# Norms and value copies of the fourth layer's projections on ScalarE, first layer's masks loaded earlier

## The chip, the core and the metric

The kernel runs on one core of a Trainium2 chip. The metric is device time in microseconds (us) from one launch to its end, as the median of several runs. The engines of the core work in parallel and wait for each other by semaphores only: TensorE (PE, matmuls and transposes, with its weight loads as PEld), VectorE (DVE), ScalarE (ACT), GpSimd (POOL), and SyncE (SP), which here issues nearly all DMA transfers. Each engine takes its own instructions strictly in the order in which the program lists them.

## The reference

Four transformer layers run one after the other on x of 4 x 1024 tokens with 128 features, in float32. Each layer adds an attention to x and then a feed-forward part, both on a layer norm of x. Two of the eight parts matter here. The first layer's attention is causal with 16 heads of width 8. The fourth layer's attention has two cosine score maps per head:

```python
def _layernorm(x, axis=-1, eps=1e-05):
    m = jnp.mean(x, axis=axis, keepdims=True)
    v = jnp.var(x, axis=axis, keepdims=True)
    return (x - m) / jnp.sqrt(v + eps)
# first layer
scores = jnp.einsum('bthd,bshd->bhts', q, k) / math.sqrt(dk)
scores = jnp.where(causal_mask, -jnp.inf, scores)
attn = jax.nn.softmax(scores, axis=-1)
# fourth layer
q = (x @ Wq.T).reshape(b, n, H, 2, DH).transpose(0, 2, 3, 1, 4)
k = (x @ Wk.T).reshape(b, n, H, 2, DH).transpose(0, 2, 3, 1, 4)
v = (x @ Wv.T).reshape(b, n, H, 2 * DH).transpose(0, 2, 1, 3)
L1 = jnp.einsum('bhnd,bhmd->bhnm', _l2norm(q1), _l2norm(k1)) * cos_scale
L2 = jnp.einsum('bhnd,bhmd->bhnm', _l2norm(q2), _l2norm(k2)) * cos_scale
...
x = x + _L3_attn_ref(_layernorm(x, axis=-1), ...)
```

So the fourth layer's projections take the norm of x, multiply it with three weights, and bring each group of 8 columns of q and k to unit length.

## The kernel before

The 4096 tokens lie as 32 tiles of 128, four tiles to a chunk of 512, eight chunks in all (CHUNKS). Each stage of a layer is a block of the program in which every engine has its own list of instructions; between blocks all engines meet at a barrier. No scheduler reorders anything: the order on an engine is the order in which its function (`_(act)`, `_(dve)` and so on) calls the steps.

**The first layer's front.** `project` ("p0") computes q, k and v chunk by chunk and SP stores them to DRAM scratch. From chunk 3 on, after a chunk's stores, SP also calls `load_early` of `NarrowOperands`, which issues the first loads of q and k for the attention that follows. When SP has seen its last stores land, the block ends at a barrier. Then `narrow_attention` ("a0") starts: SP first issues three mask loads (line 1140: ident2, mask_b2, mask_wide), then rows of ones (line 1144) and more operands. TensorE (`te.wait_ge(masks_loaded, 48)`) and VectorE wait for all three masks before their first score slot (lines 1181 and 1340). The names in the trace have digits left out: a_ident is ident2, a_mask_b is mask_b2, and p_ and a_ stand for any layer's projections and attention.

**The fourth layer's projections.** `project_cosine` ("p3") works through the eight chunks, one chunk per round of about 10 us. For one chunk:

- `norm` (VectorE, line 1788): four instructions, one per tile, subtract the mean and multiply by 1/deviation, into xn.
- `turn_rows` (TensorE) transposes xn, `take` (ScalarE, line 1715) copies it out of PSUM as xnT, `products` (TensorE) multiplies it with Wq and Wk into nat_ps.
- `squares` (ScalarE, line 1723) squares both products, `sums` (VectorE, line 1796) adds them in groups of 8 and clamps, `roots` (ScalarE, line 1730) takes the square root, `units` (VectorE, lines 1804 to 1817) takes the reciprocal, refines it and scales q and k.
- `turn_units` (TensorE) transposes the unit vectors; then three items (q times a scale, k, q times a gain) are each split into three bfloat16 parts: `high` (ScalarE, lines 1739 and 1741), `remainder` (VectorE, lines 1837 and 1840), `middle` (ScalarE, line 1747) and the last part on GpSimd (line 1777). SP stores them.
- `values` (TensorE) multiplies xnT with Wv into the one bank v_ps, and `values_out` (VectorE, line 1827) copies it into vpad, spread to 16 of every 32 columns.

In the round of chunk c, ScalarE runs squares(c+1), high of item 0, take(c+2), high of item 1, middle 0, roots(c+1), high 2, middle 1, middle 2. VectorE runs sums(c+1), remainder 0, norm(c+3), remainder 1, units(c+1), remainder 2, values_out(c+1). The norms of chunks 0 to 2 and values_out(0) come ahead of the rounds. So norm(c+3) occurs in the first five rounds only.

Of the kernel before, what the change touches and what calls it, by code (L numbers as in the profile page):

```python
# [1045 lines left out]
class NarrowOperands:  # L1046


    def __init__(self, nc, ctx, name, shape, qs, ks, vs):
# [10 lines left out]
        self.qs, self.ks, self.vs = qs, ks, vs  # L1060

    def load_qk(self, sp, u, parts=range(len(PAIR_PARTS))):
# [13 lines left out]
    def load_early(self, sp, c):  # L1076

        self.load_qk(sp, 0, range(2 * (c - 3), min(2 * (c - 2), len(PAIR_PARTS))))


def narrow_attention(nc, name, shape, operands, scale, ctx_nat, consts, floor=None, fills=None, soft=None):
# [4 lines left out]
    with ExitStack() as ctx:  # L1086
# [6 lines left out]
        def sem(n):  # L1093
            return nc.alloc_semaphore(f"{name}_{n}")

        ident = consts["ident"]
        ident2, mask_b2 = (sb(n, [P, 2, P], BF16) for n in ("ident2", "mask_b2"))
        mask_wide = sb("mask_wide", [P, CH])
        R, NB = GROUPS, 4
# [12 lines left out]

        ones_loaded, masks_loaded, preset = sem("ones_loaded"), sem("masks_loaded"), sem("preset")
        max_loaded = [sem(f"max_loaded{i}") for i in range(R)]
# [13 lines left out]
        def _(sp):  # L1128
# [8 lines left out]

            if shape.causal:
                for n, tile in (("ident2", ident2), ("mask_b2", mask_b2), ("mask_wide", mask_wide)):
                    sp.dma_start(tile[:], consts[n]).then_inc(masks_loaded, 16)  # L1140
            for i in range(R):
# [454 lines left out]
def project_cosine(nc, name, src, mv, rstd, wq, wk, wv, factors, ql, qd, ks, vs, ident, operands):  # L1596

    ITEMS, RING, GROUP = 3, 6, 8
    groups = CH // GROUP
    with ExitStack() as ctx:  # L1600
# [10 lines left out]
        xn = [sb(f"xn{i}", [P, CH]) for i in range(3)]  # L1611
        xnT = [sb(f"xnT{i}", [P, CH]) for i in range(3)]
# [11 lines left out]
             "loaded", "xn_done", "xT_ready", "xT_done", "nat_ready", "sq_done", "ss_done", "root_done", "step",  # L1624
             "unit_done", "unitT_ready", "hi_done", "rem_done", "mid_done", "lo_done", "v_ready", "v_done", "v_preset"))
        stored = [sem(f"stored{i}") for i in range(RING)]
        v_stored = [sem(f"v_stored{i}") for i in range(2)]
# [27 lines left out]
        def _(te):  # L1655
            def turn_rows(c):

                te.wait_ge(xn_done, c + 1)
# [50 lines left out]
        def _(act):  # L1709
# [34 lines left out]
            def middle(n):  # L1744

                act.wait_ge(rem_done, n + 1)
                nc.scalar.activation(parts[n % RING][:, 1, :], rem[n % RING][:], ACT.Copy).then_inc(mid_done, 1)

            take(0)
            squares(0)  # L1750
            take(1)
            roots(0)
            for c in range(CHUNKS):
                if c + 1 < CHUNKS:
                    squares(c + 1)
                high(ITEMS * c)
                if c + 2 < CHUNKS:
                    take(c + 2)
                high(ITEMS * c + 1)
                middle(ITEMS * c)  # L1760
                if c + 1 < CHUNKS:
# [19 lines left out]
        def _(dve):  # L1781
            def norm(c):

                if c >= 3:
                    dve.wait_ge(xT_ready, c - 2)
# [35 lines left out]

            def values_out(c):

                dve.wait_ge(v_ready, c + 1)
                if c >= 2:
                    dve.wait_ge(v_stored[c % 2], c // 2 * 16)
                nc.vector.tensor_copy(vpad[c % 2][:, :, :, 0:16], v_ps[:].rearrange("p (t h v) -> p t h v", t=CPT, v=16)) \
                    .then_inc(v_done, 1)

            def remainder(n):  # L1830
# [12 lines left out]

            for c in range(3):
                norm(c)
            sums(0)
            units(0)
            dve.wait_ge(v_preset, 4)
            values_out(0)
            for c in range(CHUNKS):  # L1850
                if c + 1 < CHUNKS:
                    sums(c + 1)
                remainder(ITEMS * c)
                if c + 3 < CHUNKS:
                    norm(c + 3)
                remainder(ITEMS * c + 1)
                if c + 1 < CHUNKS:
                    units(c + 1)
                remainder(ITEMS * c + 2)
                if c + 1 < CHUNKS:  # L1860
                    values_out(c + 1)

# [1206 lines left out]
def four_layers(nc, a, out):  # L3069

    with ExitStack() as ctx:
# [28 lines left out]
        with cleared_semaphores(nc):  # L3100
            with ExitStack() as inner:
                shape = NarrowShape(True)
                operands = NarrowOperands(nc, inner, "a0", shape, scratch[0], scratch[1], scratch_v)
                project(nc, "p0", x, mv, rstd, a["L0_Wq"], a["L0_Wk"], a["L0_Wv"], scratch[0], scratch[1], scratch_v, ident,
# [8 lines left out]
        with cleared_semaphores(nc):  # L3113
            with ExitStack() as inner:
                shape = NarrowShape(False)
                operands = NarrowOperands(nc, inner, "a1", shape, scratch[0], scratch[1], scratch_v)
# [119 lines left out]
```

## Time and profile before

| what | value |
|---|---|
| median of 3 runs | 3596.66 us (3596.16 to 3596.76) |
| the profiled execution: its own time, its span | 3575.11 us, 3573.2 us |
| PE, DVE, ACT, POOL busy | 2981.4, 2616.7, 2150.4, 451.6 us (83, 73, 60, 13% of the span) |
| mean granted TensorE clock | 0.924 |
| first layer's attention starts at | 66.05 us, after the barrier |
| fourth layer's projections | from 2529.14 us to the barrier before 2624.36 us |

The span runs from the first to the last instruction of one profiled execution; its own time is 1.9 us longer. A row of the timeline gives the start, the length in us, the engine, the line in the kernel, the operation and its tiles, the count, and in brackets how long the engine sat idle before it and who released it. Lengths of neighbouring instructions on one engine can overlap a little, so the distance from start to start is what one costs its engine. Busy shares over the whole span say little about a stage of 95 us, so the stages are read by their own stretches.

### The profile page before, as it was taken

To read this page: it belongs to the slowest core of one execution; us is meant where nothing else is said; L and a number is where in the kernel's file an instruction comes from. 1 tells how busy PE (TensorE), PEld (TensorE's weight loads), DVE (VectorE), ACT (ScalarE), POOL (GpSimd) and SP (SyncE) were. 2 spreads that over 40 slices of the span, in tenths; PEclk is the share of its full clock that TensorE was granted. 3 is DMA by queue.
4 is the path that set the end of the run, shared out by engine and by line. 5 is a ranking of instruction groups with operands and counts; after the bars stand their busy time and mean duration, and the time that the engine had idled before them with its cause. 6 is when DMAs were issued, how large, how long until landed. Compare 5 with 4: busy or idle time off the path is not lost. (4 is left out here: it accounts for less than half of the span.)

```text
span 3573.2 us, 51682 instructions
## 1 busy us (share of the span) xinstructions
PE 2981.4 (83%) x18320; PEld 1203.9 (34%) x18320; DVE 2616.7 (73%) x6042; ACT 2150.4 (60%) x2740; POOL 451.6 (13%) x633
## 2 busy tenths in 40 slices
PE   5999997896999999985799998967469988889836
PEld 2333333443122222223355555545322222222214
DVE  6999973666999999946566666640868888888821
ACT  2566673323377777773355555522369999899822
POOL 2000001333000000000000000014220011102023
PEclk7899998997799999997899999978779999999968
DMA  4443202343211111000000000011362222221102
GB/s 146 58 106 62 33 13 48 64 80 112 30 27 27 22 22 22 12 3 3 31 1 1 1 7 7 1 54 50 106 140 33 33 33 39 27 30 23 53 24 74
DMA packets 172975, 148.27 MB, mean 41 GB/s; under 512 B 79672, under 2 KB 130632, under 8 KB 172720
## 3 DMA queue, kind: packets, MB, share of 16 engines
q1 hardware_dynamic: 168624, 137.21, 19.2%
q0 software_dynamic: 4096, 7.78, 0.7%
q8 instruction: 145, 2.38, 0.3%
q14 instruction: 110, 0.90, 0.1%
HBM read 95.13 MB, written 49.68 MB: 41 GB/s over the span
## 5 line engine op out<-in xcount | busy, mean ns | idle before, releaser
L1321 ACT ACTIVATE a_probs<-a_scores 128x1024 f32<-128x1024 f32 (+3 forms) x896 | 791.5, 932 | 374.1 <-PE a_scores L1203 233.9
L1344 DVE TENSOR_REDUCE a_part_max<-a_slot_ps 128x1 f32<-128x512 f32 x1280 | 798.6, 684 | 30.9 <-PE a_slot_ps L1181 29.6
L2341 DVE TENSOR_TENSOR a_probs<-a_logit_ps,a_gate 128x1024 f32<-128x1024 f32 x512 | 602.4, 1219 | 98.8 <-ACT a_gate L2200 97.5
L1181 PE MATMUL a_slot_ps<-a_k_op,a_q_op 48*128 48x512 bf16 (+3 forms) x1792 | 579.1, 380 | 95.6 <-DMA a_mask_wide<-in_mask_wide 17.9
L2205 ACT ACTIVATE a_probs<-a_probs 128x2048 f32<-128x2048 f32 x256 | 488.1, 1907 | 7.7 <-DVE a_probs L2341 7.6
L1203 PE MATMUL a_scores<-a_q_op,a_k_op 51*128 51x512 bf16 (+3 forms) x1792 | 452.4, 361 | 7.1 <-ACT a_probs L1321 6.1
L1223 PE MATMUL a_o_ps<-a_probs,a_v_op 128*32 128x512 f32 (+3 forms) x3584 | 437.9, 561 | 1.2 <-ACT a_o_sb L1308 0.6
L1181 PEld LDWEIGHTS a_slot_ps<-a_k_op,a_q_op 48*128 48x128 bf16 x1792 | 150.2, 94 | 697.5 <-DVE a_part_max L1344 469.2
L2106 PE MATMUL a_logit_ps<-space 96*128 96x512 bf16 x1024 | 303.3, 387 | 71.2 <-DVE a_probs L2341 62.4
L2200 ACT ACTIVATE a_gate<-a_diff_ps 128x1024 f32<-128x1024 f32 x256 | 261.6, 1022 | 55.2 <-PE a_diff_ps L2106 47.5
L2119 PE MATMUL a_o_ps<-a_probs,a_v_op 128*32 128x512 f32 x2048 | 274.0, 607 | 7.0 <-DVE a_o_sb L2334 3.1
L1340 DVE CUSTOM_DVE_ANT_0 a_slot_ps<-a_slot_ps,a_mask_wide 128x128 f32<-128x128 f32 (+3 forms) x512 | 237.0, 516 | 5.1 <-PE a_slot_ps L1181 4.1
L757 ACT ACTIVATE a_turned_sb<-a_turn_ps 128x512 f32<-128x512 f32 x192 | 93.6, 488 | 208.0 <-PE a_turn_ps L632 207.8
L747 ACT ACTIVATE space<-space,a_lows 128x128 f32<-128x128 f32 (+7 forms) x256 | 195.2, 767 | 4.0 <-DVE a_lows L841 4.0
L632 PE MATMUL a_turn_ps<-ident_sb,space 128*128 128x128 f32 x1152 | 167.1, 277 | 22.7 <-DVE a_turned_sb L852 18.0
L852 DVE COPY a_turned_sb<-a_turn_ps 128x512 f32<-128x512 f32 x192 | 106.6, 555 | 95.6 <-PE a_turn_ps L632 95.1
L2106 PE MATMUL a_diff_ps<-space 96*128 96x512 bf16 x512 | 157.1, 389 | 15.1 <-DMA a_v_op<-scratch_v 15.1
L841 DVE CUSTOM_DVE_ANT_0 space<-a_score_ps,a_mask 128x512 f32<-128x512 f32 (+3 forms) x256 | 138.7, 587 | 37.3 <-PE a_score_ps L619 37.2
L2106 PEld LDWEIGHTS a_logit_ps<-space 96*128 96x128 bf16 x1024 | 77.0, 98 | 263.9 <-DVE a_probs L2341 219.4
L632 PEld LDWEIGHTS a_turn_ps<-ident_sb,space 128*128 128x128 f32 x1152 | 132.6, 141 | 70.1 <-issue 32.1
L619 PE MATMUL a_score_ps<-a_kT,a_qT 64*128 64x512 f32 (+3 forms) x768 | 152.3, 516 | 1.1 <-DVE a_lows L841 1.0
L646 PE MATMUL a_o_ps<-a_turned_sb,a_v 128*64 128x512 f32 (+3 forms) x768 | 149.9, 512 | 0.0
(400 smaller groups left out, 3758.3 us busy)
## 6 DMA issues: line engine op xcount, KB each, us to landing
e_coef<-coef_dram SPq DMA_DIRECT2D x16, 1024.0 KB, 9.9
a_q_op<-scratch_q SPq DMA_DIRECT2D x384, 32.0 KB
a_k_op<-scratch_k SPq DMA_DIRECT2D x384, 32.0 KB
scratch_q<-p_parts SPq DMA_DIRECT2D x24, 384.0 KB, 3.4
scratch_k<-p_parts SPq DMA_DIRECT2D x24, 384.0 KB, 3.4
space<-scratch_k SPq DMA_DIRECT2D x192, 32.0 KB
space<-scratch_g SPq DMA_DIRECT2D x192, 32.0 KB
space<-scratch_q SPq DMA_DIRECT2D x192, 32.0 KB
```

Source lines behind the costliest of these rows:

```text
L632: mm = nc.tensor.transpose(turn_ps[j][:, t * P:(t + 1) * P], rows_of(u, h, t)[0][:, j, kb * P:(kb + 1) * P], ident[:])
L1181: nc.tensor.matmul(out[:, 0:width], q_op[g][r0:r0 + MAX_ROW, e, qt * P:(qt + 1) * P], k_op[g][r0:r0 + MAX_ROW, e, kh * CH:kh * CH + width] ...
L1203: return nc.tensor.matmul(scores[e][:, jj, off:CH], k_op[g][r0:r1, e, kb * P:(kb + 1) * P], q_op[g][r0:r1, e, hq * CH + off:(hq + 1) * CH] ...
L1223: mm = nc.tensor.matmul(o_ps[32 * j:32 * (j + 1), off:CH], v_op[g][:, kb, 32 * j:32 * (j + 1)], probs[(u * S + n) % NB][:, j, off:CH], sta ...
L1321: nc.scalar.activation(probs[gs % NB][:, 2 * e:2 * e + 2, off:CH], scores[e][:, :, off:CH], ACT.Exp, scale=scale).then_inc(probs_done, 1)
L1340: nc.vector.tensor_tensor_reduce(out=slot[:, 0:w], in0=slot[:, 0:w], in1=mask_wide[:, CH - w:CH], scale=1.0, scalar=-3e38, op0=ALU.add, op ...
L1344: nc.vector.tensor_reduce(part_max[u % 2][:, kh, col:col + 1], slot[:, 0:w], axis=AX.X, op=ALU.max).then_inc(slot_done, 1)
L2106: mm = nc.tensor.matmul(out[:, j, :], ops[g][0][:, j, kb * P:(kb + 1) * P], q[:, j, hq * CH:(hq + 1) * CH], start=True, stop=True)
L2119: mm = nc.tensor.matmul(o_ps[c0:c0 + 32, :], v_op[g][:, kb, j * 32:(j + 1) * 32], probs[gs % 4][:, m, j, :], start=kb == 0, stop=kb == KB - 1)
L2200: nc.scalar.activation(gate[gs % 2][:], diff_ps[:], ACT.Tanh).then_inc(gate_done, 1)
L2205: nc.scalar.activation(tile[:], tile[:], ACT.Exp).then_inc(exp_done, 1)
L2341: nc.vector.tensor_tensor(probs[gs % 4][:, m, :, :], logit_ps[m][:], gate[gs % 2][:], op) \
```

## The change

Three things change.

1. **Norms.** The norms of chunks 3 to 7 leave VectorE. ScalarE does them as four activations per chunk with the function Identity, with scale = 1/deviation and bias = shift, both one number per partition, where shift = -mean/deviation. Shift is computed once by one new VectorE instruction behind norm(0). On ScalarE norm(c+3) stands between middle 0 and roots(c+1). TensorE waits for them on a semaphore of their own (xn_later).
2. **Value copies.** All eight `values_out` leave VectorE. ScalarE runs values_out(c) as a Copy activation at the head of the round of chunk c, ahead of squares(c+1).
3. **Masks.** The three mask tiles and their semaphore belong to `NarrowOperands` now. SP issues their loads in `load_early` at chunk 3 of the first layer's projections, ahead of the first q and k loads, in place of after the barrier.

The core of the diff:

```diff
     def load_early(self, sp, c):
+        if self.causal and c == 3:
+            for n, tile in (("ident2", self.ident2), ("mask_b2", self.mask_b2), ("mask_wide", self.mask_wide)):
+                sp.dma_start(tile[:], self.consts[n]).then_inc(self.masks_loaded, 16)
         self.load_qk(sp, 0, range(2 * (c - 3), min(2 * (c - 2), len(PAIR_PARTS))))
...
-            if shape.causal:
-                for n, tile in (("ident2", ident2), ("mask_b2", mask_b2), ("mask_wide", mask_wide)):
-                    sp.dma_start(tile[:], consts[n]).then_inc(masks_loaded, 16)
...
+            def norm(c):
+                act.wait_ge(shift_done, 1)
+                act.wait_ge(xT_ready, c - 2)
+                for t in range(CPT):
+                    tile = c * CPT + t
+                    ins = nc.scalar.activation(xn[c % 3][:, t * D:(t + 1) * D], src[:, tile * D:(tile + 1) * D], ACT.Identity,
+                                               bias=shift[:, tile:tile + 1], scale=rstd[:, tile:tile + 1])
+                ins.then_inc(xn_later, 1)
...
+            act.wait_ge(v_preset, 4)
             for c in range(CHUNKS):
+                values_out(c)
                 if c + 1 < CHUNKS:
                     squares(c + 1)
...
                 middle(ITEMS * c)
+                if c + EARLY < CHUNKS:
+                    norm(c + EARLY)
                 if c + 1 < CHUNKS:
                     roots(c + 1)
...
-            for c in range(3):
+            norm(0)
+            nc.vector.scalar_tensor_tensor(out=shift[:], in0=mv[:, :, 0], scalar=-1.0, in1=rstd[:], op0=ALU.mult, op1=ALU.mult) \
+                .then_inc(shift_done, 1)
+            for c in range(1, EARLY):
                 norm(c)
...
                 remainder(ITEMS * c)
-                if c + 3 < CHUNKS:
-                    norm(c + 3)
                 remainder(ITEMS * c + 1)
                 if c + 1 < CHUNKS:
                     units(c + 1)
                 remainder(ITEMS * c + 2)
-                if c + 1 < CHUNKS:
-                    values_out(c + 1)
```

ScalarE's list, one round of the fourth layer's projections, in the kernel before:

```order
L1747 ACTIVATE p_parts<-p_rem 128x512 x2
L1723 ACTIVATE p_square<-p_nat_ps 128x512 x2
L1741 ACTIVATE p_parts<-p_unit_ps,factors 128x512
L1715 ACTIVATE p_xnT<-p_x_ps 128x512
L1739 ACTIVATE p_parts<-p_unit_ps 128x512
L1747 ACTIVATE p_parts<-p_rem 128x512
L1730 ACTIVATE p_root<-p_ss 128x128
L1741 ACTIVATE p_parts<-p_unit_ps,factors 128x512
L1747 ACTIVATE p_parts<-p_rem 128x512 x2
```

The same place in the changed kernel (p_vpad is the value copy, p_xn the norm):

```order
L1754 ACTIVATE p_parts<-p_rem 128x512 x2
L1771 ACTIVATE p_vpad<-p_v_ps 128x32x16
L1730 ACTIVATE p_square<-p_nat_ps 128x512 x2
L1748 ACTIVATE p_parts<-p_unit_ps,factors 128x512
L1722 ACTIVATE p_xnT<-p_x_ps 128x512
L1746 ACTIVATE p_parts<-p_unit_ps 128x512
L1754 ACTIVATE p_parts<-p_rem 128x512
L1762 ACTIVATE p_xn<-x_sb,p_shift,rstd 128x128 x4
L1737 ACTIVATE p_root<-p_ss 128x128
L1748 ACTIVATE p_parts<-p_unit_ps,factors 128x512
L1754 ACTIVATE p_parts<-p_rem 128x512 x2
```

The value copy has come in between the middle parts and the squares, and the four norm instructions between a middle part and the root; the rest keeps its order.

VectorE's list from the end of one round into the next, in the kernel before (p_rem is a remainder, p_ss the sums):

```order
L1817 TENSOR_TENSOR p_unit<-p_nat_ps,p_root 128x512 x2
L1840 SCALAR_TENSOR_TENSOR p_rem<-p_unit_ps,factors,p_parts 128x512
L1827 COPY p_vpad<-p_v_ps 128x32x16
L1796 TENSOR_REDUCE p_ss<-p_square 128x64 x2
L1799 TENSOR_SCALAR p_ss<-p_ss 128x128
L1840 SCALAR_TENSOR_TENSOR p_rem<-p_unit_ps,factors,p_parts 128x512
L1788 TENSOR_SCALAR p_xn<-x_sb,mv,rstd 128x128 x4
L1837 TENSOR_TENSOR p_rem<-p_unit_ps,p_parts 128x512
L1804 RECIPROCAL p_root<-p_root 128x128
```

And in the changed kernel:

```order
L1844 TENSOR_TENSOR p_unit<-p_nat_ps,p_root 128x512 x2
L1859 SCALAR_TENSOR_TENSOR p_rem<-p_unit_ps,factors,p_parts 128x512
L1823 TENSOR_REDUCE p_ss<-p_square 128x64 x2
L1826 TENSOR_SCALAR p_ss<-p_ss 128x128
L1859 SCALAR_TENSOR_TENSOR p_rem<-p_unit_ps,factors,p_parts 128x512
L1856 TENSOR_TENSOR p_rem<-p_unit_ps,p_parts 128x512
L1831 RECIPROCAL p_root<-p_root 128x128
```

The copy to p_vpad ahead of the sums and the four norms between two remainders are gone.

SyncE's list at chunk 3 of the first layer's projections, in the changed kernel:

```order
L169 DMA scratch_q<-p_parts 128x3x512
L169 DMA scratch_k<-p_parts 128x3x512
L172 DMA scratch_v<-p_v_sb 128x512
L1084 DMA a_ident<-in_ident 128x256
L1084 DMA a_mask_b<-in_mask_b 128x256
L1084 DMA a_mask_wide<-in_mask_wide 128x512
L1074 DMA a_q_op<-scratch_q 8x2x1024
L1074 DMA a_k_op<-scratch_k 8x2x1024
```

And at the barrier (the branches) between the first layer's projections and its attention, in the kernel before:

```order
L169 DMA scratch_q<-p_parts 128x3x512
L169 DMA scratch_k<-p_parts 128x3x512
L172 DMA scratch_v<-p_v_sb 128x512
L123 UNCONDITIONAL_BRANCH
L1127 UNCONDITIONAL_BRANCH
L1140 DMA a_ident<-in_ident 128x256
L1140 DMA a_mask_b<-in_mask_b 128x256
L1140 DMA a_mask_wide<-in_mask_wide 128x512
L1144 DMA a_k_op<-in_one_rows 3x2048 x8
```

And at that barrier in the changed kernel:

```order
L169 DMA scratch_q<-p_parts 128x3x512
L169 DMA scratch_k<-p_parts 128x3x512
L172 DMA scratch_v<-p_v_sb 128x512
L123 UNCONDITIONAL_BRANCH
L1133 UNCONDITIONAL_BRANCH
L1147 DMA a_k_op<-in_one_rows 3x2048 x8
```

The three mask loads stood behind the branches, ahead of the rows of ones; now they stand behind the stores of chunk 3, ahead of the first early loads.

## Rows read from the trace of the kernel before

**Rows 1.** One round: its length, then busy us (count) of PE, PEld, DVE, ACT, POOL.

```profile
2553.38:2563.32 9.94, 5.98 (x38) 5.55 (x38) 9.15 (x18) 5.19 (x11) 3.61 (x4) 0.84 0.47 171
```

**Rows 2.** ScalarE in that round (start, duration in us, line, operation, idle before).

```profile
2552.23 0.63 ACT L1747 ACTIVATE p_parts<-p_rem 128x512 bf16<-128x512 f32 x1 [4.30 <-DVE p_rem L1840]
2552.77 1.06 ACT L1723 ACTIVATE p_square<-p_nat_ps 128x512 f32<-128x512 f32 x2
...
2554.29 0.61 ACT L1715 ACTIVATE p_xnT<-p_x_ps 128x512 f32<-128x512 f32 x1
2554.77 0.62 ACT L1739 ACTIVATE p_parts<-p_unit_ps 128x512 bf16<-128x512 f32 x1
2555.61 0.63 ACT L1747 ACTIVATE p_parts<-p_rem 128x512 bf16<-128x512 f32 x1 [0.23 <-DVE p_rem L1840]
2556.15 0.29 ACT L1730 ACTIVATE p_root<-p_ss 128x128 f32<-128x128 f32 x1
2556.35 0.67 ACT L1741 ACTIVATE p_parts<-p_unit_ps,factors 128x512 bf16<-128x512 f32 x1
...
2562.17 0.63 ACT L1747 ACTIVATE p_parts<-p_rem 128x512 bf16<-128x512 f32 x1 [4.30 <-DVE p_rem L1840]
```

**Rows 3.** VectorE in the same round.

```profile
2553.38 1.28 DVE L1796 TENSOR_REDUCE p_ss<-p_square 128x64 f32<-128x512 f32 x2 [0.58 <-ACT p_square L1723]
...
2555.50 1.11 DVE L1788 TENSOR_SCALAR p_xn<-x_sb,mv,rstd 128x128 f32<-128x128 f32 x4
...
2557.12 0.95 DVE L1804 RECIPROCAL p_root<-p_root 128x128 f32<-128x128 f32 x1
...
2562.05 0.68 DVE L1827 COPY p_vpad<-p_v_ps 128x512 f32<-128x512 f32 x1
2563.32 1.28 DVE L1796 TENSOR_REDUCE p_ss<-p_square 128x64 f32<-128x512 f32 x2 [0.59 <-ACT p_square L1723]
```

**Rows 4.** VectorE in a later round that has no norm.

```profile
2593.16 1.28 DVE L1796 TENSOR_REDUCE p_ss<-p_square 128x64 f32<-128x512 f32 x2 [0.59 <-ACT p_square L1723]
...
2596.25 0.95 DVE L1804 RECIPROCAL p_root<-p_root 128x128 f32<-128x128 f32 x1 [0.30 <-ACT p_root L1730]
```

**Rows 5.** ScalarE at the end of that round and at the last unit.

```profile
2601.30 0.63 ACT L1747 ACTIVATE p_parts<-p_rem 128x512 bf16<-128x512 f32 x1 [3.98 <-DVE p_rem L1840]
...
2611.76 0.69 ACT L1741 ACTIVATE p_parts<-p_unit_ps,factors 128x512 bf16<-128x512 f32 x1 [0.55 <-PE p_unit_ps L1691]
```

**Rows 6.** TensorE's first matmul of the first layer's attention.

```profile
69.68 0.50 PE L1181 MATMUL a_slot_ps<-a_k_op,a_q_op 48*128 48x128 bf16 x3 [17.87 <-DMA a_mask_wide<-in_mask_wide]
```

**Rows 7.** SyncE's issues around the first layer's masks (issue time and length).

```profile
42.59 0.85 SPq L1070 DMA_DIRECT2D a_q_op<-scratch_q  x1
...
46.38 0.39 SPq L169 DMA_DIRECT2D scratch_q<-p_parts  x1
47.87 0.38 SPq L169 DMA_DIRECT2D scratch_k<-p_parts  x1
...
66.05 0.34 SPq L1140 DMA_DIRECT2D a_ident<-in_ident  x1
...
67.39 2.87 SPq L1144 DMA_DIRECT2D a_k_op<-in_one_rows  x8
```

**Rows 8.** ScalarE, groups by shape: count, busy us, mean ns, idle before.

```profile
L747 ACT ACTIVATE space<-space,a_lows 128x128 f32<-128x128 f32 x32 | 12.4, 391 | 0.0
...
L228 ACT ACTIVATE p_xnT<-p_t_ps,p_gain_sb 128x512 f32<-128x512 f32 x8 | 6.0, 768 | 19.6 <-DMA p_vb_sb<-in_L_bv 19.5
```

**Rows 9.** ScalarE at that start: the squares of chunk 1.

```profile
2539.29 1.21 ACT L1723 ACTIVATE p_square<-p_nat_ps 128x512 f32<-128x512 f32 x2
```

**Rows 10.** VectorE at the start of the fourth layer's projections.

```profile
2537.31 0.69 DVE L1796 TENSOR_REDUCE p_ss<-p_square 128x64 f32<-128x512 f32 x1 [0.54 <-ACT p_square L1723]
...
2542.85 0.68 DVE L1827 COPY p_vpad<-p_v_ps 128x512 f32<-128x512 f32 x1
...
2547.18 0.94 DVE L1804 RECIPROCAL p_root<-p_root 128x128 f32<-128x128 f32 x1
```

More of the change, by code:

```diff
@@ L1046, with __init__ @@
 class NarrowOperands:
-    def __init__(self, nc, ctx, name, shape, qs, ks, vs):
+    def __init__(self, nc, ctx, name, shape, qs, ks, vs, consts):
         def sb(n, shp, dt=FP32):
@@ L1060, in __init__ @@
         self.qs, self.ks, self.vs = qs, ks, vs
+        self.causal, self.consts = shape.causal, consts
+        self.ident2, self.mask_b2 = (sb(n, [P, 2, P], BF16) for n in ("ident2", "mask_b2"))
+        self.mask_wide = sb("mask_wide", [P, CH])
+        self.masks_loaded = nc.alloc_semaphore(f"{name}_masks_loaded")
     def load_qk(self, sp, u, parts=range(len(PAIR_PARTS))):
@@ L1096, in narrow_attention @@
         ident = consts["ident"]
-        ident2, mask_b2 = (sb(n, [P, 2, P], BF16) for n in ("ident2", "mask_b2"))
-        mask_wide = sb("mask_wide", [P, CH])
+        ident2, mask_b2, mask_wide, masks_loaded = operands.ident2, operands.mask_b2, operands.mask_wide, operands.masks_loaded
         R, NB = GROUPS, 4
@@ L1111, in narrow_attention @@
         o_ps = ps("o_ps", [P, CH])
-        ones_loaded, masks_loaded, preset = sem("ones_loaded"), sem("masks_loaded"), sem("preset")
+        ones_loaded, preset = sem("ones_loaded"), sem("preset")
         max_loaded = [sem(f"max_loaded{i}") for i in range(R)]
@@ L1596, in project_cosine @@
 def project_cosine(nc, name, src, mv, rstd, wq, wk, wv, factors, ql, qd, ks, vs, ident, operands):
-    ITEMS, RING, GROUP = 3, 6, 8
+    ITEMS, RING, GROUP, EARLY = 3, 6, 8, 3
     groups = CH // GROUP
@@ L1610, in project_cosine @@
         w = [sb(f"w{i}", [P, D]) for i in range(3)]
-        xn = [sb(f"xn{i}", [P, CH]) for i in range(3)]
+        xn, shift = [sb(f"xn{i}", [P, CH]) for i in range(3)], sb("shift", [P, TILES])
         xnT = [sb(f"xnT{i}", [P, CH]) for i in range(3)]
@@ L1625, in project_cosine @@
              "unit_done", "unitT_ready", "hi_done", "rem_done", "mid_done", "lo_done", "v_ready", "v_done", "v_preset"))
+        shift_done, xn_later = sem("shift_done"), sem("xn_later")
         stored = [sem(f"stored{i}") for i in range(RING)]
@@ L1656, in turn_rows @@
             def turn_rows(c):
-                te.wait_ge(xn_done, c + 1)
+                if c < EARLY:
+                    te.wait_ge(xn_done, c + 1)
+                else:
+                    te.wait_ge(xn_later, c - EARLY + 1)
                 if c > 0:
@@ L1747, in middle, with values_out @@
                 nc.scalar.activation(parts[n % RING][:, 1, :], rem[n % RING][:], ACT.Copy).then_inc(mid_done, 1)
+            def norm(c):
[6 more added lines that the diff above has]
+                ins.then_inc(xn_later, 1)
+            def values_out(c):
+                act.wait_ge(v_ready, c + 1)
+                if c >= 2:
+                    act.wait_ge(v_stored[c % 2], c // 2 * 16)
+                nc.scalar.activation(vpad[c % 2][:, :, :, 0:16], v_ps[:].rearrange("p (t h v) -> p t h v", t=CPT, v=16), ACT.Copy) \
+                    .then_inc(v_done, 1)
             take(0)
@@ L1820, in units @@
                         .then_inc(unit_done, 1)
[L1822 to L1828, printed above, removed]
             def remainder(n):
@@ L1847, in _ @@
             units(0)
-            dve.wait_ge(v_preset, 4)
-            values_out(0)
             for c in range(CHUNKS):
@@ L3102, in four_layers @@
                 shape = NarrowShape(True)
-                operands = NarrowOperands(nc, inner, "a0", shape, scratch[0], scratch[1], scratch_v)
+                operands = NarrowOperands(nc, inner, "a0", shape, scratch[0], scratch[1], scratch_v, consts)
                 project(nc, "p0", x, mv, rstd, a["L0_Wq"], a["L0_Wk"], a["L0_Wv"], scratch[0], scratch[1], scratch_v, ident,
@@ L3115, in four_layers @@
                 shape = NarrowShape(False)
-                operands = NarrowOperands(nc, inner, "a1", shape, scratch[0], scratch[1], scratch_v)
+                operands = NarrowOperands(nc, inner, "a1", shape, scratch[0], scratch[1], scratch_v, consts)
                 project(nc, "p1", xn1, mv, rstd, a["L1_Wq"], a["L1_Wk"], a["L1_Wv"], scratch[0], scratch[1], scratch_v, ident,
```

2 lines of the change are left out of this document (removed).

## The prediction

> **What bounds the kernel now.** I looked first at where the two places of the change lie in the timeline, then at each engine's busy time in one round of the fourth layer's projections, then at each engine's order of work in that round, and last at SyncE and TensorE around the first layer's masks.
>
> In a round of 9.94 us VectorE is busy for 9.15 and ScalarE for 5.19 [rows 1]. That looks like a round set by VectorE, but both engines wait in it. ScalarE waits 4.30 us for VectorE's last remainder, then runs middle 2 at 2562.17 [rows 2]. VectorE waits 0.59 us for the squares that ScalarE runs behind middle 2 [rows 3]. So a round is one closed chain over both engines, and I cut it at three marks: the start of the sums (S), the reciprocal behind the root (R), and middle 2 (M).
>
> - S to R is 2557.12 - 2553.38 = 3.74 us, R to M is 2562.17 - 2557.12 = 5.05, and M to the next S is 2563.32 - 2562.17 = 1.15. Together they are 9.94 [rows 2, 3].
> - In the later round without a norm, S to R is 2596.25 - 2593.16 = 3.09, and VectorE has waited 0.30 us for the root [rows 4]. R to M is again 2601.30 - 2596.25 = 5.05 [rows 4, 5].
>
> The 3.09 is made of ScalarE's part: S to middle 0 is 2555.61 - 2553.38 = 2.23 (middle 0 waits for remainder 0, which follows the sums), middle 0 to the root 0.54, the root 0.29 and 0.03 until VectorE goes on [rows 2, 3]. So with VectorE's norms gone the root is late next, only 0.65 us behind.
>
> In the first layer TensorE's first slot starts at 69.68, after 17.87 us of idling that a mask's landing ended [rows 6]. SyncE issued the masks from 66.05 on, its first work behind the barrier [rows 7].
>
> **The change part by part.** *Norms.* VectorE loses four norms (1.11 us from first to last end) per round [rows 3], but ScalarE gets four between middle 0 and the root. It takes them in order, so the root starts N later, N being what four cost. R then lies 3.09 + N behind S, against 3.74 now: each such round changes by N - 0.65. The trace shows no such activation, so I bound it. The root has the same 128x128 shape without pointer operands; from it to the next start are 0.20 us, so N is at least 0.80 [rows 2]. With 512 columns, an activation with pointers for both scale and bias takes 0.768 [rows 8], against 0.61 without [rows 2]: 0.16 more, a little over 0.08 per pointer. An activation with one pointer and 128x128 takes 0.391, with an accumulation that the norms lack [rows 8]. I take 0.20 + 0.17 = 0.37, so N = 1.48, near that last row less the 0.09 by which neighbours overlap (0.29 long, 0.20 apart) and with one pointer more. The far end is 0.39 + 0.10 = 0.49 without any overlap, N = 1.96.
>
> *Value copies.* At the head of a round the copy stands between middle 2 and the squares, so M to S grows by one copy. Like the other plain copies of 512 columns from PSUM it should cost 2554.77 - 2554.29 = 0.48 [rows 2]; its far end is a length of 0.69, the longest such activation [rows 5]. VectorE's copy (0.68) fell into the time in which it waits for the squares anyway [rows 3], so its removal gives nothing in the rounds. The first and the last copy hide. The first stands behind the first root, where ScalarE has finished the squares of chunk 1 by 2540.50 [rows 9] and VectorE is only ready for their sums at 2542.85 [rows 10]. The last falls into 0.55 us in which ScalarE waits for TensorE [rows 5]. Six lie on the chain.
>
> *Start.* The sums of chunk 1 can take the place of VectorE's first copy at 2542.85, and R of the first round is then 2542.85 + 3.09 + N, against 2547.18 [rows 10]: N - 1.24. The new shift instruction delays the second and third norm on VectorE a little; VectorE waits 0.54 us for the second square right after [rows 10], which covers it. Without that cover it costs about what one norm does, 1.11 / 4 = 0.28.
>
> The rows of the fourth layer together: (N - 1.24) + 4 x (N - 0.65) + 6 x 0.48 = 5N - 0.96, which is +6.4 us at N = 1.48. The ends are +3.0 (N = 0.80) and 8.8 + 6 x 0.21 = +10.1 (N = 1.96, copies of 0.69). The stores and the barrier behind move along, since the last parts that they wait for come from M. ScalarE's norm also has TensorE wait on it (the transposes of the chunk after next), but the result is taken only behind the next M, 5 us later.
>
> *Masks.* With the masks there before the barrier, TensorE's first slot can start just behind 66.05, say at 66.2: 3.5 us sooner. What follows (VectorE's maxima, GpSimd's parts, SyncE's loads) hangs on those slots and moves along; the ones and the next operands are issued 67.39 - 66.05 = 1.34 us sooner [rows 7]. Late next would be the first q and k operands, but their loads were issued before the last stores on which the barrier waited. The cost is three issues, 1.34 us, in the middle of the projections. SyncE waits there for work: the store at 46.38 is issued by 46.77 and the next goes at 47.87 [rows 7], so 1.10 us of it is covered and the rest nearly, by the gap ahead of 46.38. Issues can be longer while the queue is loaded (0.85 at 42.59 [rows 7]); three of 0.9 leave 1.6 uncovered. So the gain is 3.5, with ends 1.9 and 3.6.
>
> **Sum.** +6.4 - 3.5 = +2.9 us, with ends of 3.0 - 3.6 = -0.6 and 10.1 - 1.9 = +8.2. The profiled execution of 3575.11 us (its span of 3573.2 and 1.9 around it) would become 3578.0. The median shown is 0.6% above that execution; scaled so, 2.9 us stay 2.9. I predict 3596.66 + 2.9 = 3599.6 us.
>
> **The rivals.** *VectorE sets the round (faster).* For it speaks its 92% [rows 1]. Then a round would lose the norms (1.0) and the copy (0.68): 5 x 1.7 + 0.68 for the sixth and 0.6 at the start, about 9.8, with the masks 13.3: 3583. Against it speak the round without norms, which is bound by the root [rows 4], and the new order, which puts work ahead of that root. The Trainium skill states the rule behind this rival (Perfetto Trace Analysis, section Optimizing Scalar/DVE Operations): where VectorE is saturated, handing some of its work to ScalarE can make sense. By that rule the time would be this rival's; the trace agrees on the load but not on what sets the round. Chance 8%.
>
> *The masks give nothing.* If the first slot waits for its operands instead, or SyncE passes its delay on to the barrier, the 3.5 is lost and +6.4 remains: 3603. For it speaks that the block ends only when SyncE has seen its last stores land; against it the wait of 1.10 us [rows 7]. Chance 10%.
>
> *ScalarE's norms cost much more (slower).* Place: between middle 0 and the root. If an activation with two pointers costs ScalarE as much as the 512-column middle parts last, 0.63 [rows 2], five rounds carry N = 2.52: +11.6 - 3.5 = +8.1, 3604.8. It decides from N = 2.33 on (0.58 per norm), where 5N - 0.96 - 3.5 passes 7.2. For it: no row shows a run of such instructions. Against it: 0.391 [rows 8]. Chance 12%, in which I count a table load per switch from Identity to the root too; the order of the changed kernel has none there.
>
> **How the numbers follow.** A measurement can tell 0.2% of this kernel, 7.2 us: faster is below 3589.5, slower above 3603.9. The forecast has 70%, and with the mask rival (10%) it lies within 0.2%: 80%. Faster has 8%, slower 12%. The range is 3593 to 3605: the upper end is the sum of the far costs, the lower one lies under -0.6 by about 3 us for a norm that ScalarE's waits hide.
>
> **What would show it.** In the changed profile the rounds of the fourth layer's projections with a norm take about 11.25 us (4.57, 5.05 and 1.63), those without 9.77; VectorE idles some 1.5 us ahead of the reciprocal, put down to ScalarE's root, and near 1.1 ahead of the sums. Four norms on ScalarE start 0.37 apart. TensorE's first slot in the first layer starts within 0.3 us of the barrier, and SyncE's last store ahead of it is not later than now. The forecast is wrong if the rounds come out at 9.9 or less, if norms start over 0.58 apart, or if the first layer's attention starts later than now.

## The result and the profile after

The changed kernel takes 3602.15 us (median of 15 runs, 3596.83 to 3606.63) against 3596.38 of before (15 runs beside it). The ratio is 1.0017, with a 95% interval of 1.0009 to 1.0025, or 3 to 9 us more. The forecast was 3599.6 in a range of 3593 to 3605, with no change beyond 0.2% as the likeliest case. The time lies in the range; the forecast rise of 2.9 us lies at the lower edge of what was measured.

The two profiled spans (3573.2 and 3595.0) must not be subtracted: most of their difference lies in stretches whose instructions the change leaves alone. From the start of the second layer's attention to that of the fourth layer's projections, the profile of before takes 1644.6 us and that of after 1655.1, and behind the fourth layer's projections, to the end of the span, 948.8 and 954.4. So I compare stage by stage.

The same round of the fourth layer's projections in the changed kernel, ScalarE (start, length, line, operation; [rows 2] of before):

```profile
2561.32 0.63 ACT L1754 ACTIVATE p_parts<-p_rem 128x512 bf16<-128x512 f32 x1 [3.98 <-DVE p_rem L1859]
2561.85 0.58 ACT L1771 ACTIVATE p_vpad<-p_v_ps 128x512 f32<-128x512 f32 x1
2562.33 1.07 ACT L1730 ACTIVATE p_square<-p_nat_ps 128x512 f32<-128x512 f32 x2
...
2565.18 0.63 ACT L1754 ACTIVATE p_parts<-p_rem 128x512 bf16<-128x512 f32 x1 [0.23 <-DVE p_rem L1859]
2565.72 1.63 ACT L1762 ACTIVATE p_xn<-x_sb,p_shift,rstd 128x128 f32<-128x128 f32 x4
2567.26 0.29 ACT L1737 ACTIVATE p_root<-p_ss 128x128 f32<-128x128 f32 x1
...
2572.63 0.63 ACT L1754 ACTIVATE p_parts<-p_rem 128x512 bf16<-128x512 f32 x1 [3.98 <-DVE p_rem L1859]
```

The value copy takes 0.48 at the head (2561.85 to 2562.33). The four norms hold ScalarE from 2565.72 until the root starts at 2567.26: 1.54 us, 0.385 each.

VectorE in that round ([rows 3] of before), with what ended an idle time in brackets:

```profile
2562.95 1.28 DVE L1823 TENSOR_REDUCE p_ss<-p_square 128x64 f32<-128x512 f32 x2 [1.67 <-ACT p_square L1730]
2567.59 0.95 DVE L1831 RECIPROCAL p_root<-p_root 128x128 f32<-128x128 f32 x1 [1.84 <-ACT p_root L1737]
2568.57 0.29 DVE L1833 TENSOR_TENSOR p_newton<-p_root 128x128 f32<-128x128 f32 x1
2568.90 1.12 DVE L1835 TENSOR_TENSOR p_newton<-p_newton,p_ss 128x128 f32<-128x128 f32 x1
2574.26 1.28 DVE L1823 TENSOR_REDUCE p_ss<-p_square 128x64 f32<-128x512 f32 x2 [1.67 <-ACT p_square L1730]
```

And VectorE in a round without a norm ([rows 4] of before):

```profile
2608.20 1.28 DVE L1823 TENSOR_REDUCE p_ss<-p_square 128x64 f32<-128x512 f32 x2 [1.67 <-ACT p_square L1730]
2611.30 0.95 DVE L1831 RECIPROCAL p_root<-p_root 128x128 f32<-128x128 f32 x1 [0.30 <-ACT p_root L1737]
...
2617.97 1.28 DVE L1823 TENSOR_REDUCE p_ss<-p_square 128x64 f32<-128x512 f32 x2 [1.67 <-ACT p_square L1730]
```

Sums to reciprocal is now 2567.59 - 2562.95 = 4.64 us against 3.74, and VectorE waits 1.84 of it for the root. The wait ahead of the sums is 1.67 against 0.59. Reciprocal to middle 2 is unchanged, 2572.63 - 2567.59 = 5.04. A round with a norm takes 2574.26 - 2562.95 = 11.31 us against 9.94, one without 2617.97 - 2608.20 = 9.77 against 9.29. Both are close to the marks that the prediction named (11.25 and 9.77).

SyncE's issues in the first layer, the masks among them and the first behind the barrier ([rows 7] of before):

```profile
43.16 0.85 SPq L1084 DMA_DIRECT2D a_ident<-in_ident  x1
44.06 0.67 SPq L1084 DMA_DIRECT2D a_mask_b<-in_mask_b  x1
44.77 0.47 SPq L1084 DMA_DIRECT2D a_mask_wide<-in_mask_wide  x1
45.29 0.38 SPq L1074 DMA_DIRECT2D a_q_op<-scratch_q  x1
...
47.73 0.30 SPq L1074 DMA_DIRECT2D a_k_op<-scratch_k  x1
48.08 0.40 SPq L169 DMA_DIRECT2D scratch_q<-p_parts  x1
48.68 0.39 SPq L169 DMA_DIRECT2D scratch_k<-p_parts  x1
...
49.81 1.25 SPq L1074 DMA_DIRECT2D a_q_op<-scratch_q  x1
...
67.11 2.91 SPq L1147 DMA_DIRECT2D a_k_op<-in_one_rows  x8
```

Two more of SyncE's issues in the kernel before, the last load ahead of the store at 46.38 and the first load behind chunk 4's stores:

```profile
45.83 0.30 SPq L1070 DMA_DIRECT2D a_k_op<-scratch_k  x1
...
48.82 0.54 SPq L1070 DMA_DIRECT2D a_q_op<-scratch_q  x1
```

TensorE's first slot in the changed kernel ([rows 6] of before):

```profile
67.29 0.47 PE L1184 MATMUL a_slot_ps<-a_k_op,a_q_op 48*128 48x128 bf16 x3 [12.26 <-PEq L123]
```

TensorE's first slot follows the barrier (67.11) by 0.18 us, against 3.63. The barrier itself is at 67.11 against 66.05. Of these 1.06 us, 0.55 were there before any mask was issued: the first store of the projections starts at 23.96 in this execution and at 23.41 in that of before. The other 0.51 is the masks' price in this pair of profiles. The store behind chunk 3's loads goes out 4.92 us after the first issue of that group (48.08 - 43.16) against 3.79 (46.38 - 42.59), so it is 1.13 late; the next store is only 0.24 late (48.68 - 43.16 = 5.52 against 47.87 - 42.59 = 5.28).

### The profile page after: what moved, and what is told of

It reads as the page before. It is cut to its first block and busy times, and to the rows that moved or that the text cites. A ratio compares the mean times of both kernels' runs of the same rounds, so it can differ in the third digit from the quotient of the medians.

```text
span 3595.0 us, 51688 instructions
## 1 busy us (share of the span) xinstructions
PE 2992.8 (83%) x18320; PEld 1209.3 (34%) x18320; DVE 2609.3 (73%) x6015; ACT 2161.8 (60%) x2768; POOL 450.9 (13%) x633
```

## Experiments

All ratios are against the kernel before, on the same chip. "Round" is one of the fourth layer's projections with a norm, from sums to sums; S, R and M are its marks as in the prediction.

| kernel | S to R | R to M | M to S | round | first slot behind the barrier | ratio (95%) |
|---|---|---|---|---|---|---|
| before | 3.74 | 5.05 | 1.15 | 9.94 | 3.63 | 1 |
| changed | 4.64 | 5.04 | 1.63 | 11.31 | 0.18 | 1.0017 (1.0009 to 1.0025) |
| masks only | 3.74 | 5.05 | 1.15 | 9.94 | 0.19 | 0.9996 (0.9986 to 1.0006) |
| norms and copies only | 4.63 | 5.04 | 1.64 | 11.31 | 3.75 | 1.0020 (1.0009 to 1.0031) |
| norms only | 4.63 | 5.04 | 1.15 | 10.82 | 3.96 | 1.0021 (1.0010 to 1.0031) |
| copies only | 3.74 | 5.05 | 1.64 | 10.43 | 3.84 | 1.0018 (1.0007 to 1.0028) |
| both ahead of middle 2 | 3.09 | 5.04 | 1.15 | 9.28 | 3.76 | 0.9992 (0.9982 to 1.0003) |
| the same, root ahead of middle 0 | 2.72 | 5.29 | 1.15 | 9.16 | 3.79 | 0.9999 (0.9988 to 1.0009) |
| masks at chunk 1 | as before | | | 9.93 | 0.19 | 0.9992 (0.9983 to 1.0001) |
| last two together | 2.71 | 5.29 | 1.15 | 9.15 | 0.19 | 0.9978 (0.9969 to 0.9987) |
| changed, norms behind the root | 3.10 | 4.21 | 1.63 | 8.94 | 0.19 | 0.9979 (0.9970 to 0.9988) |
| changed, one pointer per norm | 4.27 | 5.04 | 1.63 | 10.94 | 0.19 | (one run) |
| all behind the root, masks at chunk 1 | 3.09 | 4.21 | 1.15 | 8.45 | 0.19 | 0.9964 (0.9951 to 0.9978) |

**Each part alone.** The first two split the change into its parts; the next two split the ScalarE part.

```diff
# masks only: the change's NarrowOperands and narrow_attention, project_cosine of before
# norms and copies only: the change's project_cosine, the rest of before
# norms only: that, with the copies back on VectorE
-                values_out(c)            (ScalarE, head of the round)
+                if c + 1 < CHUNKS:       (VectorE, behind remainder 2)
+                    values_out(c + 1)
# copies only: project_cosine of the change, with the norms back on VectorE
-                if c + EARLY < CHUNKS:   (ScalarE, ahead of the root)
-                    norm(c + EARLY)
+                if c + EARLY < CHUNKS:   (VectorE, behind remainder 0)
+                    norm(c + EARLY)
```

Masks only. 

> The kernel before with only the third part of the change (masks loaded at chunk 3). Chain theory: the first slot on TensorE follows the barrier by 0.2 us in place of 3.6, the barrier itself comes about 0.5 us later because the three issues lengthen SyncE's work, so the first layer's attention gains about 3 us and the whole 3 us (ratio 0.9992); a round of the fourth layer's projections stays at 9.94 us. Rival, that the early loads cost as much as they give: first slot not sooner than 69.0 us, ratio 1.000.

Norms and copies only. 

> The kernel before with only the norms and value copies on ScalarE. Chain theory: 11.31 us a round with a norm, 9.77 without, the fourth layer's projections 102 to 103.5 us in place of 95.2, the whole +7 to +8 us (ratio 1.0020 to 1.0023). Rival, that the loss seen in the whole comes from the slower stretch of the third layer's attention in the profile of the changed kernel and not from these rounds: ratio 1.000 to 1.001 with the same rounds.

Norms only. 

> Norms of later chunks on ScalarE, value copies back on VectorE, masks as before. Chain theory: sums to reciprocal 4.64 us, middle 2 to the sums back at 1.15, so 10.84 us a round with a norm and 9.29 without; the projections about 100 us. Rival, that VectorE's load sets the round: 9.94 minus the norm, 8.9 us.

Copies only. 

> Value copies on ScalarE, norms on VectorE, masks as before. Chain theory: sums to reciprocal 3.74 us as before, middle 2 to the sums 1.63, so 10.42 us a round with a norm and 9.77 without; the projections about 98 us. Rival, that VectorE's load sets the round: 9.94 minus the copy, 9.3 us.

The rounds came out as the chain has them, to 0.02 us. VectorE as the bound is refuted twice: with norms alone taken from it the round grows from 9.94 to 10.82, with copies alone to 10.43. VectorE in one round with the copies only, sums, reciprocal and the next sums:

```profile
2577.53 1.28 DVE L1807 TENSOR_REDUCE p_ss<-p_square 128x64 f32<-128x512 f32 x2 [1.67 <-ACT p_square L1724]
...
2581.27 0.94 DVE L1815 RECIPROCAL p_root<-p_root 128x128 f32<-128x128 f32 x1
...
2587.96 1.28 DVE L1807 TENSOR_REDUCE p_ss<-p_square 128x64 f32<-128x512 f32 x2 [1.67 <-ACT p_square L1724]
```

It waits 1.67 us ahead of the sums, in which its own copy used to lie, and goes into the reciprocal at 3.74 as before. In the kernel's time, the ScalarE part alone has 1.0020, close to the full change, while the masks alone are not told from no change (the expected 0.9992 lies in their interval). Norms alone and copies alone each cost the kernel about as much as both together, which the rounds do not explain; more on that under "The sum".

**The masks.** Masks at chunk 1, against the changed kernel's `load_early` (for c == 1 it issues only the masks):

```diff
-                if c >= 3:
+                if c == 1 or c >= 3:
                     load_early(sp, c)
...
-        if self.causal and c == 3:
+        if c < 3:
...
+            return
```

> Masks only, issued at chunk 1 of the first layer's projections, where SyncE waits about 4 us for work, in place of chunk 3. Chain theory: the barrier comes no later than in the kernel before counted from the first load's landing, the first slot follows it by 0.2 us, gain 3.5 us (ratio 0.999). Rival, that the 384 KB delay the projections themselves: the barrier comes 0.5 us or more later, gain 3 us or less, as at chunk 3.

From the first store of the projections to the barrier, six profiles without early masks take 42.11 to 42.82 us, mean 42.51 (before: 66.05 - 23.41 = 42.64). The four with masks at chunk 3 take 43.15 to 43.24, mean 43.19. The three with masks at chunk 1 take 42.35 to 42.89, mean 42.55. So at chunk 3 the masks cost 0.68 us, at chunk 1 nothing that stands out. The first slot moves up by 3.6 (mean 3.79 to 0.18), and the net is 2.9 at chunk 3 and 3.6 at chunk 1. The rest of the first layer's attention passes it on: from the first slot to the last unit's parts on GpSimd it takes 454.0 us in the profile of before and 454.1 in that of after. The ratio with masks at chunk 1 (0.9983 to 1.0001) agrees with a gain of 3.6 us, but is not told from no change.

**Place or amount of work.** Both moved between middle 1 and middle 2:

```diff
+            values_out(0)
             for c in range(CHUNKS):
-                values_out(c)
...
                 middle(ITEMS * c)
-                if c + EARLY < CHUNKS:
-                    norm(c + EARLY)
...
                 middle(ITEMS * c + 1)
+                if c + EARLY < CHUNKS:
+                    norm(c + EARLY)
+                if c + 1 < CHUNKS:
+                    values_out(c + 1)
                 middle(ITEMS * c + 2)
```

> The same work on ScalarE as in the change (norms and value copies), but both stand between middle 1 and middle 2, where ScalarE waits about 4 us for VectorE; masks as before. Chain theory: nothing of it lies on the chain, so sums to reciprocal 3.09, reciprocal to middle 2 5.05, middle 2 to sums 1.15: 9.29 us in every round, the projections about 91.5 us, the whole -3.5 to -4 us (ratio 0.999). Rival, that the work costs wherever ScalarE does it (its load, or its reads beside VectorE's): rounds of 10 to 11.3 us and the whole slower than before.

VectorE's marks in one round of this kernel:

```profile
2574.74 1.28 DVE L1822 TENSOR_REDUCE p_ss<-p_square 128x64 f32<-128x512 f32 x2 [1.18 <-ACT p_square L1727]
...
2577.83 0.95 DVE L1830 RECIPROCAL p_root<-p_root 128x128 f32<-128x128 f32 x1 [0.30 <-ACT p_root L1734]
...
2584.02 1.28 DVE L1822 TENSOR_REDUCE p_ss<-p_square 128x64 f32<-128x512 f32 x2 [1.18 <-ACT p_square L1727]
```

Reciprocal follows sums by 3.09 us. ScalarE's root, norms, copy and middle 2 in the same round:

```profile
2577.51 0.29 ACT L1734 ACTIVATE p_root<-p_ss 128x128 f32<-128x128 f32 x1
...
2578.80 1.64 ACT L1759 ACTIVATE p_xn<-x_sb,p_shift,rstd 128x128 f32<-128x128 f32 x4
2580.33 0.58 ACT L1768 ACTIVATE p_vpad<-p_v_ps 128x512 f32<-128x512 f32 x1
2582.87 0.63 ACT L1751 ACTIVATE p_parts<-p_rem 128x512 bf16<-128x512 f32 x1 [1.96 <-DVE p_rem L1858]
```

ScalarE does the same instructions at the same price (2578.80 to 2580.33 is 1.53), then still waits 1.96 us for middle 2. The round is 9.28. So it is not ScalarE's amount of work that costs: the same work in this place costs the round nothing.

Next, the root ahead of middle 0 on top of that:

> As e5_gap, and the root stands ahead of middle 0. Chain theory: the root waits for the sums' clamp and no longer for remainder 0, VectorE goes from remainder 1 straight to the reciprocal, sums to reciprocal about 2.75 in place of 3.09: 8.95 us a round if the rest of the chain keeps its 5.05. Rival: GpSimd's parts meet VectorE's refinement of the root at another point and the rest grows by what was won, 9.3 us a round.

Sums to reciprocal fell to 2.72, but 0.25 of the gain was lost: reciprocal to middle 2 grew from 5.04 to 5.29. VectorE's first two steps behind the reciprocal in such a round:

```profile
2575.71 0.55 DVE L1832 TENSOR_TENSOR p_newton<-p_root 128x128 f32<-128x128 f32 x1
2576.30 1.12 DVE L1834 TENSOR_TENSOR p_newton<-p_newton,p_ss 128x128 f32<-128x128 f32 x1
```

The first takes 0.55 in place of the 0.29 that it has in the changed kernel: it ends at 2576.26, behind a GpSimd part that runs from 2574.96 for 1.16 us. So the rival was right in kind, with 0.25 of the 0.37 that were won. The round is 9.16; the ratio of 0.9999 doesn't show it. With the masks of chunk 1:

> e6_gap_root and e7_masks_chunk1 together. Chain theory: the gains add, -3.5 from the masks and -6 from the projections (rounds of 8.95), about -9 us, ratio 0.9975. Rival: the refinement eats the earlier root (rounds of 9.3), -7 us, ratio 0.998.

Measured 0.9978; its interval holds the figures of both theories. The rounds of 9.15 lie between theirs.

**Norms behind the root.** One swap in the changed kernel:

```diff
-                if c + EARLY < CHUNKS:
-                    norm(c + EARLY)
                 if c + 1 < CHUNKS:
                     roots(c + 1)
+                if c + EARLY < CHUNKS:
+                    norm(c + EARLY)
```

> The changed kernel with one swap on ScalarE: the root ahead of the four norms in place of behind them; value copies and masks as in the change. Chain theory: sums to reciprocal falls from 4.64 to 3.09 us and middle 2 to sums stays 1.63, so a round with a norm takes at most 9.77 us, 1.54 less than in the changed kernel, and the projections some 8 us less. A second effect is possible: middle 1 comes 1.54 later, so GpSimd's next part no longer falls on VectorE's refinement of the root (one instruction of 1.1 us that otherwise takes 0.29); then reciprocal to middle 2 is 4.2 to 4.4 in place of 5.05 and the round 9.0 to 9.2. Whole: against before ratio 0.998 to 0.999. Rival, that ScalarE's amount of work is what costs: rounds stay near 11.3 and the ratio near 1.0017.

ScalarE in one round of this kernel, from the root to middle 2:

```profile
2566.92 0.29 ACT L1737 ACTIVATE p_root<-p_ss 128x128 f32<-128x128 f32 x1
2567.12 1.63 ACT L1762 ACTIVATE p_xn<-x_sb,p_shift,rstd 128x128 f32<-128x128 f32 x4
...
2571.46 0.63 ACT L1754 ACTIVATE p_parts<-p_rem 128x512 bf16<-128x512 f32 x1 [1.61 <-DVE p_rem L1859]
```

The root no longer waits for the norms. VectorE's reciprocal and the two steps behind it:

```profile
2567.25 0.95 DVE L1831 RECIPROCAL p_root<-p_root 128x128 f32<-128x128 f32 x1 [0.30 <-ACT p_root L1737]
2568.24 0.29 DVE L1833 TENSOR_TENSOR p_newton<-p_root 128x128 f32<-128x128 f32 x1
2568.56 0.29 DVE L1835 TENSOR_TENSOR p_newton<-p_newton,p_ss 128x128 f32<-128x128 f32 x1
```

The step that takes 1.12 us in the changed kernel takes 0.29. GpSimd's two parts in that stretch:

```profile
2567.09 1.16 POOL L1806 TENSOR_TENSOR p_parts<-p_rem,p_parts 128x512 bf16<-128x512 f32 x1 [2.71 <-ACT p_parts L1754]
2569.92 1.15 POOL L1806 TENSOR_TENSOR p_parts<-p_rem,p_parts 128x512 bf16<-128x512 f32 x1 [1.67 <-ACT p_parts L1754]
```

And GpSimd's two parts in the changed kernel, in the round whose VectorE rows stand above:

```profile
2565.89 1.15 POOL L1806 TENSOR_TENSOR p_parts<-p_rem,p_parts 128x512 bf16<-128x512 f32 x1 [2.71 <-ACT p_parts L1754]
2568.72 1.15 POOL L1806 TENSOR_TENSOR p_parts<-p_rem,p_parts 128x512 bf16<-128x512 f32 x1 [1.68 <-ACT p_parts L1754]
```

In the changed kernel GpSimd's part starts at 2568.72, VectorE's second refinement at 2568.90, and that refinement, 1.12 long, ends at 2570.02, only behind GpSimd's part (2569.87). With middle 1 later, GpSimd starts at 2569.92, when VectorE is through with the refinement, and the same instruction takes 0.29. So swapping two steps saves 1.54 on one side of the reciprocal and 0.83 on the other, and the round falls from 11.31 to 8.94. The same instructions on the same engines make the kernel faster than before, 0.9979.

**The price of a norm.** One pointer operand per norm; this leaves the subtraction of the mean out of the norms of chunks 3 to 7.

```diff
-  src[...], ACT.Identity, bias=shift[:, tile:tile + 1], scale=rstd[:, tile:tile + 1])
+  src[...], ACT.Copy, scale=rstd[:, tile:tile + 1])
```

> The changed kernel with norms on ScalarE that take one pointer operand (scale) and no bias; this leaves the subtraction of the mean out of the norms of chunks 3 to 7. If each pointer operand costs ScalarE about 0.09 us, the four norms take 1.54 - 4 x 0.09 = 1.17 us from the first to the root, and a round 10.94 us in place of 11.31. If the price lies in the instruction and not in its pointers, both stay at 1.54 and 11.31.

ScalarE's four norms and the root behind them:

```profile
2557.03 1.26 ACT L1762 ACTIVATE p_xn<-x_sb,rstd 128x128 f32<-128x128 f32 x4
2558.20 0.29 ACT L1737 ACTIVATE p_root<-p_ss 128x128 f32<-128x128 f32 x1
```

1.17 us for four, against 1.54 with two pointers: 0.09 per pointer and norm, and a round of 10.94, shorter by the same 0.37. The Trainium skill gives about 93 ns for each pointer operand (ScalarE: Activation LUTs, section What ACT_TABLE_LOAD costs); the trace agrees, 0.37 / 4 = 0.0925.

**The best version.** Copies and norms both behind the root, masks at chunk 1 (the masks' edit as above):

```diff
+            values_out(0)
             for c in range(CHUNKS):
-                values_out(c)
...
                 middle(ITEMS * c)
+                if c + 1 < CHUNKS:
+                    roots(c + 1)
                 if c + EARLY < CHUNKS:
                     norm(c + EARLY)
                 if c + 1 < CHUNKS:
-                    roots(c + 1)
+                    values_out(c + 1)
                 high(ITEMS * c + 2)
```

> Norms and value copies both on ScalarE directly behind the root, masks issued at chunk 1. Chain theory: sums to reciprocal 3.10, reciprocal to middle 2 4.21 as with the norms behind the root alone, middle 2 to sums back at 1.15: 8.46 us a round with a norm, 0.48 less than there. In the two rounds without a norm the copy alone delays middle 1 by 0.48, so part of VectorE's stall may stay: 8.5 to 9.3. The projections about 88 us, the whole about -10 us against before, ratio 0.997. Rival, that a round can't fall below VectorE's busy time: VectorE is busy some 7.3 us in it, so this decides only at 7.3; if the transposes of TensorE or GpSimd's parts take over as the bound, rounds stay at 8.9 and the ratio at 0.998.

3582.43 us, 0.9964 of before and faster than both kernels. Rounds are 8.45, as the sum of the marks has them, and the rounds without a norm fall to 8.46 as well, since the copy alone pushes GpSimd's part far enough. One round took 8.71. There ScalarE's copy waited 0.96 us for a store of vpad (second row):

```profile
2569.79 1.63 ACT L1765 ACTIVATE p_xn<-x_sb,p_shift,rstd 128x128 f32<-128x128 f32 x4
2572.39 0.60 ACT L1774 ACTIVATE p_vpad<-p_v_ps 128x512 f32<-128x512 f32 x1 [0.96 <-DMA scratch_v<-p_vpad]
2573.45 0.63 ACT L1757 ACTIVATE p_parts<-p_rem 128x512 bf16<-128x512 f32 x1
2574.38 0.63 ACT L1757 ACTIVATE p_parts<-p_rem 128x512 bf16<-128x512 f32 x1 [0.30 <-DVE p_rem L1864]
```

## Why the prediction was right, and where it was off

**The chain.** Right, at each mark: S to R, R to M and M to S. The sum over the rounds was +6.44 us at N = 1.48. From the first to the last reciprocal of these rounds the profile of before takes 66.12 and that of after 72.85, +6.73. The difference is N itself, 1.54 in place of 1.48, five times over. The step was sound and its size short by 4%: I had set a pointer operand at 0.085 and measured is 0.09 and a little. Two of the waits named as signs were too small: VectorE idles 1.84 us ahead of the reciprocal and 1.67 ahead of the sums, where I had 1.5 and 1.1. The 0.30 that it waited for the root before, and the 0.6 that its own copy used to fill, had to be added.

**VectorE's work taken away gives nothing.** Right; the two experiments with one part each show it, and the rival of 3583 is refuted.

**The start.** The term was right, but a single profile hides it. Counted from the first reciprocal, the sums of chunk 1 come after 4.03 us in all four profiles with the first copy on VectorE and after 3.43 in all nine with it on ScalarE: the -0.60. Counted from the start of the stage it is lost in the profile of after, whose first reciprocal comes 10.98 us into the stage against 10.28 of before. The new shift instruction isn't the cause: the first sums start 6.96 us into the stage in both. The profiles fall into two groups that cut across the edits, 10.24 to 10.38 (before, five of the experiments with new norms or copies, and the one with one pointer) and 10.97 or 10.98 (among them masks only, whose projections are those of before), and once 12.76. What goes with it is TensorE's clock: over the first 9.26 us of the stage the granted clock is 0.61 to 0.63 in all profiles of the first group and 0.50 (1.2 GHz) in all others. That the clock is the cause is argued from these rows and was not tried.

**The end of the stage.** From GpSimd's last part to the next stage the profile of before takes 7.01 us, that of after 7.75, and all eleven others 7.45 to 8.01. Before is the odd one here, so I don't count the 0.74.

**The masks.** Mechanism right, size off: 2.9 in place of 3.5. The price of the issues and its cover came out as reckoned. The three issues take 0.85, 0.67 and 0.47, more than the 1.34 set for them, but the first load behind them is then issued in 0.38 in place of 0.85, so that at the end of these loads SyncE is 1.33 us late (48.03 - 43.16 = 4.87 against 46.13 - 42.59 = 3.54). At chunk 4's store of k, behind the wait of 1.10, 0.24 of that is left. What the sum put at nothing lies behind it: the first load after chunk 4's stores holds SyncE for 1.01 to 1.27 us in the four profiles with masks at chunk 3, and for 0.52 to 0.61 in the nine others. From there SyncE's list stays late, and the sign that its last store would not come later failed: counted from the first store it goes out after 38.79 us against 38.01. Why that load's issue is longer isn't shown. The bound of 1.9 had room for it.

**The sum.** +6.7 - 2.9 = +3.8 us by the stages, against a forecast of +2.9 and a measured 3 to 9 us. Both sizes that were off, 0.3 in the rounds and 0.6 in the masks, were off the same way. The middle of the interval, 5.8, is 2 us above what the stages explain. With executions of one kernel spread over 10 us, that is not told from chance, and it stays open; that the time fell into the range owes this much to the range's width.

The times of two experiments don't fit their stages. With copies alone the stretch from the first to the last reciprocal grows by 2.3 us (68.45 against 66.12), and the kernel's time by 2.5 to 10. With the root ahead of middle 0 that stretch is 5.0 us shorter (61.08), and the kernel's time lies between 4.3 us less and 3.2 more. By the rounds, norms alone cost 4.4, copies alone 2.3 and both together 6.7; by the ratios they cost 7.6, 6.5 and 7.2, each to within some 4 us. For all other experiments with a ratio the sum of the stages lies in its interval. So here the rows carry the split into parts, and the ratios only the larger steps; what adds to the two times stays open.

## What to carry to other kernels

Before handing work from a busy engine to an idle one, cut the loop into its chain of waits and see whether the new place lies on it: here the norms and copies cost 6.7 us where the norms stand ahead of the root that VectorE waits for, and gain time where the same norms stand behind it. An engine that is 92% busy need not set the pace, and an engine's long wait is worth nothing to work that its list puts elsewhere. When early transfers are issued from a queue that later ends the stage, follow that queue to its last store: the new issues can be covered where they stand, and the issues behind them can still get longer.

## What the runs showed of the hardware

VectorE and GpSimd hold each other up in a way that start times decide. In the profile of the masks alone, the four norms on VectorE, which elsewhere take 1.11 us, once took 2.11 while a GpSimd part ran, and that round grew to 10.96. The last of these four norms:

```profile
2582.17 1.34 DVE L1791 TENSOR_SCALAR p_xn<-x_sb,mv,rstd 128x128 f32<-128x128 f32 x1
```

GpSimd's part beside it:

```profile
2582.22 1.21 POOL L1780 TENSOR_TENSOR p_parts<-p_rem,p_parts 128x512 bf16<-128x512 f32 x1 [2.22 <-ACT p_parts L1750]
```

And the same pair in a round of the kernel before:

```profile
2556.26 0.34 DVE L1788 TENSOR_SCALAR p_xn<-x_sb,mv,rstd 128x128 f32<-128x128 f32 x1
2556.32 1.30 POOL L1777 TENSOR_TENSOR p_parts<-p_rem,p_parts 128x512 bf16<-128x512 f32 x1 [2.22 <-ACT p_parts L1747]
```

Masks at chunk 1 has one such round too (10.94). The Trainium skill has a rule for this (SBUF — State Buffer, section Who interferes with whom): a VectorE instruction with two inputs in SBUF, or in a mode that uses both of its port pairs, contends with a GpSimd instruction that reads SBUF, for a pair that they share, and whoever issues first keeps it for the whole instruction while the other is blocked. The traces agree on the block: the norm ends at 2583.51, behind GpSimd's 2583.43, and the refinement of the root, which reads two tiles from SBUF, takes 1.12 in place of 0.29. VectorE's steps with one input in SBUF are not lengthened: with the norms behind the root, the reciprocal takes 0.95 beside the part at 2567.09. Who comes first can't be read from the starts when they lie this close. In both pairs the norm starts 0.05 or 0.06 us ahead of GpSimd; in the first the norm is held, in the second GpSimd's part takes 1.30 in place of the usual 1.15 or 1.16. Whether the norm runs in such a mode, no run shows.

A norm on ScalarE showed no such wait: with two pointers each takes 0.48 or 0.49 us in every round of every profile, also where a GpSimd part runs beside it, as at 2565.72 and 2565.89 in the changed kernel.
